# Relative logits of a convolution-attention layer: six of eight batches within the convolutions, two in the attention's prologue

### What is the reference?

```python
def rel_logits_1d(q, rel_k, h, w, perm):
    rel = jnp.einsum('bnxyd,md->bnxym', q, rel_k)
    rel = rel_to_abs(rel.reshape(B, NH * h, w, 2 * w - 1))
    rel = jnp.broadcast_to(rel.reshape(B, NH, h, w, w)[:, :, :, None], (B, NH, h, h, w, w))
    return jnp.transpose(rel, perm).reshape(B, NH, h * w, h * w)

def layer_0(x, ...):                          # x: group-normalised images
    conv_out = lax.conv_general_dilated(x, conv_w, (1, 1), 'SAME', ...) + conv_b      # 3 x 3, 192 channels
    kqv = jnp.einsum('bhwc,co->bhwo', x, qkv_w) + qkv_b                               # 8 heads of 8
    logits = jnp.einsum('bnid,bnjd->bnij', qf, kf)
    logits = logits + rel_logits_1d(qh, key_rel_w, ...) + rel_logits_1d(qh_t, key_rel_h, ...)
    weights = jax.nn.softmax(logits, axis=-1)
    attn = jnp.einsum('bnij,bnjd->bnid', weights, vf)
    ...
```

### Which lines change?

Two more batches, the first two of images 4 to 7 (`g` = 0), move into the convolutions of image 7; for that the order of units is written out for each of images 4 to 7. Batch 0 is computed between the first units of image 4, batch 1 later in image 4, batches 2 and 3 in images 5 and 6, batches 4 and 5 in image 7, where the queries of all images are known after both `kq` units. Batch 4 has its own buffer of two parts, laid over the buffers of the transposed image (`c_x_st`) and of the normalised image of even number (`c_y_even`). In the prologue two batches are left (`g` = 1); they come ahead of all logits, and their parts are written to the shared buffer, to half of `q_all` and to the third key buffer, so `a_hl` is gone. The prologue's stores stand between the loads: batch 0 of the two is stored behind group 0's loads, batch 1 behind group 1's. The loads of `va` move to the prologue, with semaphores of their own, the moves of the maxima go to ScalarE's DMA queue, and ScalarE fills the constant rows of group 1's keys after all its evictions. In the experts three semaphores are shared with others, with the same order of work.

```diff
@@ -84,11 +84,17 @@
         own = sb("c_own", [P, 2, GROUPS, HG])
         bd = sb("c_bd", [P, REL, HG])
 
-        xtok = sb("c_xtok", [P, TT, C])
-        xT = sb("c_xT", [P, KC, TOK])
+        x_st = sb("c_x_st", [P, FIRST, TOK], f32r)
+        xtok = bits(x_st[:, 0:2]).rearrange("p b n -> p (b n)").rearrange("p (t c) -> p t c", t=TT)
+        xT = bits(x_st[:, 2:4])
         y32 = sb("c_y32", [P, KC, TOK])
-        y_hi = [sb(f"c_y_hi{i}", [P, KC, HP, WP], f32r) for i in range(2)]
-        y_lo = [sb(f"c_y_lo{i}", [P, KC, HP, WP], f32r) for i in range(2)]
+        y_even = sb("c_y_even", [P, 2, KC, HP, WP], f32r)
+        y_odd = sb("c_y_odd", [P, 2, KC, HP, WP], f32r)
+        y_hi, y_lo = (y_even[:, 0], y_odd[:, 0]), (y_even[:, 1], y_odd[:, 1])
+        hl_hi = {r: hl[:, 0] for r in range(6)}
+        hl_lo = {r: hl[:, 1] for r in range(6)}
+        hl_hi[4] = x_st[:]
+        hl_lo[4] = y_even[:].rearrange("p a k y x -> p (a k y x)")[:, 0:FIRST * TOK].rearrange("p (b n) -> p b n", b=FIRST)
         st6 = sb("c_st6", [P, KC, 2, 6])
         cms = sb("c_cms", [P, 2, KC])
         cm2 = sb("c_cm2", [P, KC, 2])
@@ -120,18 +126,21 @@
         kqhi_ready, kq_ready, kq_stored = sem("c_kqhi"), sem("c_kq_s"), sem("c_kq_stored")
         va_turned, va_ready, va_stored = sem("c_va_turned"), sem("c_va_s"), sem("c_va_stored")
         q_ready, bd_ready = sem("c_q_s"), sem("c_bd_s")
-        rel_hi = sem("c_rel_hi")
-
-
-
+        rel_hi, even_stored = sem("c_rel_hi"), sem("c_even_stored")
+
+
+
+        RU = W // 4
         UNITS = [("kq", 0), ("conv0", 0), ("kq", 1), ("conv0", 1), ("v", 0), ("conv1", 0), ("v", 1), ("conv1", 1)]
-
-        UNITS_REL = UNITS[:5] + [("rel", 0), ("rel", 1), UNITS[5], ("rel", 2), ("rel", 3), UNITS[6], ("rel", 4), ("rel", 5),
-                                 UNITS[7], ("rel", 6), ("rel", 7)]
-        RU = len(UNITS_REL) - len(UNITS)
-        later = lambda b: isinstance(b, int) and b >= FIRST
-        units = lambda b: UNITS_REL if later(b) else UNITS
-        before = lambda b: FIRST * len(UNITS) + (b - FIRST) * len(UNITS_REL) if later(b) else b * len(UNITS)
+        rel = lambda r, first, end: [("rel", r * RU + n) for n in range(first, end)]
+        late = lambda r: rel(r, 0, 2) + UNITS[5:6] + rel(r, 2, 4) + UNITS[6:7] + rel(r, 4, 6) + UNITS[7:8] + rel(r, 6, 8)
+        EARLY = UNITS[0:1] + rel(0, 0, 3) + UNITS[1:2] + rel(0, 3, 6) + UNITS[2:3] + rel(0, 6, 8) + UNITS[3:5]
+        LAST = [("kq", 0), ("kq", 1), ("conv0", 0)] + rel(4, 0, 8) + UNITS[3:4] + rel(5, 0, 8) + UNITS[4:]
+        ORDER = [UNITS] * FIRST + [EARLY + late(1), UNITS[:5] + late(2), UNITS[:5] + late(3), LAST]
+        STORES_SOON = {FIRST: [0], B - 1: [4, 5]}
+        STORES_LATE = {FIRST: [1], FIRST + 1: [2], FIRST + 2: [3]}
+        units = lambda b: ORDER[b]
+        before = lambda b: sum(len(units(i)) for i in range(b))
         done = lambda b, what, t: before(b) + units(b).index((what, t)) + 1
         bank = lambda b, what, t: units(b).index((what, t)) % 4
         read = lambda b, what, t: before(b) // 4 + units(b).index((what, t)) // 4 + 2
@@ -191,6 +200,8 @@
                                 sp.dma_start(kq_d[b, g, part, kq], bits(buf[rows:rows + HG * DH])).then_inc(kq_stored, 16)
                     if ahead:
                         load(b + 2)
+                    for r in STORES_SOON.get(b, []):
+                        store_relative(b, r)
                     sp.wait_ge(unit_read[bank(b, "conv1", 1)], read(b, "conv1", 1))
                     sp.dma_start(mixT_d[b, 0], cst[:, 0, :]).then_inc(cst_stored, 16)
                     sp.dma_start(mixT_d[b, 1, 0:CONV_OUT - P], cst[0:CONV_OUT - P, 1, :]).then_inc(cst_stored, 16)
@@ -198,17 +209,24 @@
                     for g in range(GROUPS):
                         sp.dma_start(va_d[b, g].rearrange("p (t c) -> p t c", t=TT),
                                      va[:, :, HG * g:HG * (g + 1), :].rearrange("p t h c -> p t (h c)")).then_inc(va_stored, 16)
-                    if later(b):
-                        sp.wait_ge(unit_read[bank(b, "rel", RU - 1)], read(b, "rel", RU - 1))
-                        wh, g = (b - FIRST) % 2, (b - FIRST) // 2
-                        for part in range(2):
-                            sp.dma_start(rel_d[0:FIRST, g, wh, part].rearrange("b p n -> p b n"), bits(hl[:, part])).then_inc(rel_stored, 16)
+                    for r in STORES_LATE.get(b, []):
+                        store_relative(b, r)
+
+                def store_relative(b, r):
+
+                    n = r * RU + RU - 1
+                    sp.wait_ge(unit_read[bank(b, "rel", n)], read(b, "rel", n))
+                    wh, g, images = r % 2, r // 2 % 2, slice(0, FIRST) if r < 4 else slice(FIRST, B)
+                    for part, buf in enumerate((hl_hi[r], hl_lo[r])):
+                        sp.dma_start(rel_d[images, g, wh, part].rearrange("b p n -> p b n"), bits(buf)).then_inc(
+                            even_stored if r == 4 else rel_stored, 16)
 
                 for b in range(B):
                     image(b, b + 2 < B)
                 sp.wait_ge(kq_stored, KQ_DMAS * 16 * (B + 1))
                 sp.wait_ge(cst_stored, 32 * (B + 1))
                 sp.wait_ge(va_stored, 16 * GROUPS * (B + 1))
+                sp.wait_ge(even_stored, 32)
 
             @block.gpsimd
             def _(pool):
@@ -263,27 +281,31 @@
                 def image(b, s, prefetch):
                     if prefetch:
                         prep(b + 1)
-                    act.wait_ge(unit_read[bank(b, "kq", 1)], read(b, "kq", 1))
-                    act.wait_ge(kq_stored, (b + 1) * (KQ_DMAS * 16))
-                    nc.scalar.activation(kq_hi[:], kq32[:], ACT.Copy).then_inc(kqhi_ready, 1)
-                    nc.scalar.activation(q_all[DK:P, b, :], kq32[DK:P, :], ACT.Copy)
-                    act.wait_ge(kq_ready, b + 1)
-                    nc.scalar.activation(q_all[0:DK, b, :], bits(kq_lo[DK:P, :]), ACT.Copy).then_inc(q_ready, 1)
-                    if prefetch:
-                        spread(b + 1)
-                    for what, t in units(b)[units(b).index(("v", 0)):]:
-                        act.wait_ge(unit_done, done(b, what, t))
+                    for what, t in units(b):
                         u = bank(b, what, t)
-                        if what == "v":
+                        if what == "kq" and t == 1:
+                            act.wait_ge(unit_read[u], read(b, "kq", 1))
+                            act.wait_ge(kq_stored, (b + 1) * (KQ_DMAS * 16))
+                            nc.scalar.activation(kq_hi[:], kq32[:], ACT.Copy).then_inc(kqhi_ready, 1)
+                            nc.scalar.activation(q_all[DK:P, b, :], kq32[DK:P, :], ACT.Copy)
+                            act.wait_ge(kq_ready, b + 1)
+                            nc.scalar.activation(q_all[0:DK, b, :], bits(kq_lo[DK:P, :]), ACT.Copy).then_inc(q_ready, 1)
+                        elif what == "conv0" and t == 1 and prefetch:
+                            spread(b + 1)
+                        elif what == "v":
+                            act.wait_ge(unit_done, done(b, what, t))
                             nc.scalar.activation(vT[:, t * HALF:(t + 1) * HALF], acc[u][:], ACT.Copy).then_inc(unit_read[u], 1)
                             if t == 0 and prefetch:
                                 round_y(b + 1, 1 - s)
                         elif what == "conv1":
+                            act.wait_ge(unit_done, done(b, what, t))
                             nc.scalar.activation(c1lo[:, t, :], acc[u][DK:P, :], ACT.Copy).then_inc(c1lo_ready, 1)
-                        else:
-                            if t == 0 and b > FIRST:
-                                act.wait_ge(rel_stored, 32 * (b - FIRST))
-                            nc.scalar.activation(rel_target(hl[:, 0], (b - FIRST) % 2, t), rel_bank(u), ACT.Copy).then_inc(rel_hi, 1)
+                        elif what == "rel":
+                            r, n = t // RU, t % RU
+                            act.wait_ge(unit_done, done(b, what, t))
+                            if n == 0 and r in (1, 2, 3, 5):
+                                act.wait_ge(rel_stored, 32 * min(r, 4))
+                            nc.scalar.activation(rel_target(hl_hi[r], r % 2, n), rel_bank(u), ACT.Copy).then_inc(rel_hi, 1)
 
                 prep(0, first=True)
...
@@ -472,14 +495,15 @@
 
                 weights_split = {"kq": (w_split, 1), "conv0": (w0_split, KC), "v": (w_split, 2), "conv1": (w_split, 3)}
 
-                def relative(b, n, u):
-
-                    wh, g = (b - FIRST) % 2, (b - FIRST) // 2
-                    pe.wait_ge(q_ready, FIRST + 1)
+                def relative(t, u):
+
+                    r, n = t // RU, t % RU
+                    wh, g, images = r % 2, r // 2 % 2, slice(0, FIRST) if r < 4 else slice(FIRST, B)
+                    pe.wait_ge(q_ready, images.stop + 1)
                     pe.wait_ge(bd_ready, 2 * GROUPS)
```

(136 more changed lines are left out.)

### What did one profiled run look like?

The page is one execution under the profiler, slowest core; times in us unless marked ns, Lnnn a source line. Parts: engine busy times, 40 slices in busy tenths (PEclk is TensorE's granted clock), DMA queues, the critical chain, the costliest instruction groups (busy, mean ns, idle before and its releaser), DMA issues. The chain is left out here.

```text
span 2366.6 us, 28181 instructions
## 1 busy us (share of the span) xinstructions
PE 2171.2 (92%) x10536; PEld 1495.8 (63%) x10536; DVE 1337.5 (57%) x1977; ACT 1233.8 (52%) x2160; POOL 249.0 (11%) x260
## 2 busy tenths in 40 slices
PE   4999999947899999999999993799999996999997
PEld 3777888846545544455544431577777775888886
DVE  6223333225777777777777721466666653656565
ACT  1111222222377677777777772466666654656564
POOL 1000000010022221122211400000000000000000
PEclk7999999965699999999999997899999998999999
DMA  2322243386777667777667503323333116345331
GB/s 75 86 84 67 67 138 120 120 160 191 218 103 120 105 108 115 107 110 126 108 104 113 120 14 92 120 91 105 104 111 104 54 45 218 125 166 191 143 130 58
DMA packets 144951, 268.35 MB, mean 113 GB/s; under 512 B 24368, under 2 KB 88624, under 8 KB 140848
## 3 DMA queue, kind: packets, MB, share of 16 engines
q1 hardware_dynamic: 135824, 240.71, 42.4%
q0 software_dynamic: 7680, 25.17, 3.3%
q10 hardware_dynamic: 1312, 0.67, 0.1%
HBM read 156.60 MB, written 107.24 MB: 111 GB/s over the span
## 5 line engine op out<-in xcount | busy, mean ns | idle before, releaser
L642 DVE TENSOR_REDUCE a_nmax<-a_sm 128x1 f32<-128x1024 f32 x512 | 603.9, 1219 | 196.7 <-PE a_sm L662 196.7
L907 ACT ACTIVATE p_shared<-a_st 128x512 f32<-128x512 f32 x1024 | 556.7, 597 | 236.8 <-PE a_st L932 235.2
L947 PE MATMUL a_pv<-p_shared,a_va 128*32 128x512 f32 x2048 | 272.6, 604 | 0.9 <-ACT p_shared L907 0.9
L932 PE MATMUL a_st<-a_qf,a_kf 121*128 121x512 f32 x704 | 253.9, 438 | 10.2 <-ACT p_shared L907 8.0
L662 PE MATMUL a_sm<-a_kf,a_qf 120*128 120x512 f32 x704 | 218.5, 430 | 38.8 <-DMA a_kf<-kq_d 27.3
L932 PEld LDWEIGHTS a_st<-a_qf,a_kf 121*128 121x128 f32 x704 | 119.0, 188 | 208.1 <-ACT p_shared L907 197.2
L662 PEld LDWEIGHTS a_sm<-a_kf,a_qf 120*128 120x128 f32 x704 | 136.0, 203 | 76.8 <-issue 27.5
L1796 PE MATMUL x_h_ps<-x_v_hi,x_w 128*128 128x512 f32 x512 | 183.5, 400 | 0.0
L1810 PE MATMUL x_y_ps<-x_h_hi,x_w 128*128 128x512 f32 x512 | 181.1, 395 | 0.0
L1706 DVE SCALAR_TENSOR_TENSOR x_h_lo<-x_hid,x_wts,x_h_hi 128x512 fp32r<-128x512 f32 x128 | 95.8, 750 | 138.6 <-ACT x_h_hi L1667 138.5
L1663 ACT ACTIVATE x_hid<-x_h_ps,x_bias 128x512 f32<-128x512 f32 x128 | 88.2, 689 | 139.4 <-PE x_h_ps L1796 139.4
(11 more groups left out here) (251 smaller groups left out, 3608.5 us busy)
## 6 DMA issues: line engine op xcount, KB each, us to landing
x_w<-w_d SPq DMA_DIRECT2D x31, 1024.0 KB, 8.2
rel_d<-p_shared SPq DMA_DIRECT2D x12, 2048.0 KB, 11.7
a_qf<-rel_d SPq DMA_DIRECT2D x22, 512.0 KB
a_qf<-rel_d SPq DMA_DIRECT2D x44, 256.0 KB
c_xtok<-in_x SPq DMA_DIRECT2D x8, 1024.0 KB, 7.0
va_d<-c_va SPq DMA_DIRECT2D x16, 512.0 KB, 4.8
rel_d<-a_hl SPq DMA_DIRECT2D x4, 2048.0 KB, 19.8
a_va<-va_d SPq DMA_DIRECT2D x32, 256.0 KB
```

The source lines that it names most:

```text
L642: nc.vector.tensor_reduce(nmax[:, h, t:t + 1], sm[k % 2][:], axis=AX.X, op=ALU.max, negate=True).then_inc(sm_read, 1)
L907: nc.scalar.activation(probs[:, t % 2, h, half * HALF:(half + 1) * HALF], st[half][:], ACT.Exp).then_inc(exp_done, 1)
L932: nc.tensor.matmul(st[half][:], kf[j][0:ROW_M + 1, h, t * P:(t + 1) * P], qf[j][0:ROW_M + 1, h, 2 * t // TT, half * HALF:(half + 1) * HALF ...
L947: m = nc.tensor.matmul(pv[32 * h:32 * h + 32, cols], va[j][:, t, h, :], probs[:, t % 2, h, cols], start=t == 0, stop=t == TT - 1, skip_gro ...
```

### What were the times without the change?

| | |
|---|---|
| median of 3 executions | 2373.11 us (2370.45 to 2373.14) |
| the profiled execution | 2368.37 us, span 2366.6 us |
| mean granted clock of TensorE | 0.948 |
| TensorE busy (matmul, weight load) | 2171.2 us (92%), 1495.8 us (63%) |
| VectorE busy | 1337.5 us (57%) |
| ScalarE busy | 1233.8 us (52%) |

### What was expected?

TensorE, busy without a gap, bounds images 4 to 7; the prologue is bound by group 0's load and units, then maxima. Saving 54 us, adding 14 for units and 5 for waits gives -35 us: 2338 us, between 2320 and 2358 us.

### Did it help?

Run time went down by 1.6%.

The kernel after takes 2335.99 us (median of 4, 2329.80 to 2337.15), the kernel before on the same chip 2373.12 us (2370.45 to 2375.99). The ratio is 0.9838, with a 95% interval of 0.9817 to 0.9859. The stretch from there to the end differs by 4.4 us between the six profiles of this study (1737.3 to 1741.6 us), though its order of work is the same in the five kernels made from the change, and before it differs only in small things (the loads of `va` for the first two groups, a few waits).

A forecast was written before the change was run, and what follows sets the result against it.

The forecast's parts named there:

- Its sum: Whole kernel: prologue saving, added units and new waits, -54 + 14 + 5 = -35 us.
- 54 us were forecast: Attention's prologue: falls from 135 to 81 us, a saving of 54 us.
- 0.90 us for a unit there and 1.71 us in the prologue: Unit of relative logits: 0.90 us in the convolutions at full clock, 16 x 1.71 = 27 us in the prologue.
- The price in the convolutions: Images 4 to 7: two more batches of eight units cost 16 x 0.90 = 14.4 us, plus 5 us for waits.
- 5 us for new waits: Convolutions: ScalarE of image 4 waits for batch 0's store; 8 MB of stores precede image 7's last stores; 5 us.
- The load of the first group: Prologue: group 0's load, no longer sharing DMA engines with the last batch's store and group 1's queries, takes about 30 us.
- two things for the old 46 us: Old prologue: last batch's store and group 1's queries shared the full DMA engines with group 0's load; first maximum at 46 us.
- The maxima alone: Prologue after the first maximum: 36 maxima without units at 2.54 us for two, 46 us, and 3 us for transposes.
- The strongest way to a slower kernel: Stores hold the convolutions' end 20 us, group 0's load takes 46 us, group 1's comes 25 us late: about 2380 us.

### Why was the prediction right?

The forecast was 2338 us, faster with a chance of 0.94; the kernel took 2335.99 us. Its sum was -35 us; the medians differ by 37.1 us and the traces by 35.4 us at the start of the attention's main part. That it came out this close has some luck in it: the prologue gained 52.4 us where 54 us were forecast, the convolutions lost 17.0 us where 19.4 us were, and the two misses cancel.

**The main cause.** Work has left a prologue in which every us counts and goes where it costs less, and what stays in the prologue is ordered so that it hides behind the first load. The prologue, from its first load to the first exponential, fell from 135.0 to 82.6 us (-52.4), the convolutions ahead of it grew by 17.0 us. By parts of the change, each undone alone from the new kernel:

| undone alone | time | prologue | first maximum, us into it | rest of the prologue |
|---|---|---|---|---|
| nothing: the new kernel | 2335.99 us | 82.6 | 33.8 | 48.7 |
| two batches back from image 7 into the prologue | 2352.98 us | 115.1 | 66.2 | 48.8 |
| the last 4 MB store at the end of the convolutions | 2347.65 us | 94.7 | 45.8 | 48.9 |
| seven units between the logits instead of ahead of them | 2348.25 us | 92.7 | 34.5 | 58.1 |
| the old kernel | 2373.12 us | 135.0 | 46.2 | 88.8 |

Moving the two batches is worth 17.0 us; the store's early place 11.7 us; having no units between the logits 12.3 us by the medians and 10.1 us by the prologue. The three add up to 41 us by medians, a little above the whole of 37.1 us; each was measured by itself, with medians of four executions, and they needn't add up exactly. The old kernel took 2374.86 us beside these three and 2373.12 us beside the new one, so each of the three may be up to 1.7 us too large. The change is not only what its name says: with the two batches back in the prologue the kernel still took 21.9 us less than the old one beside it. More than half of the gain came with the new order of stores and units.

**A unit costs half as much in the convolutions.** The prediction put 0.90 us for a unit there and 1.71 us in the prologue. In the trace after, units of the last image's batch along y follow at 0.89 us with a granted clock of 1.00, and those of the prologue at 1.71 us with a granted clock of 0.50: TensorE paces both, at 2.4 and at 1.2 GHz. Only the batch along x in the last image is held back by its evictions: VectorE takes 1.08 us for each, and TensorE's last units there start 1.05 to 1.07 us apart, which costs 0.5 us over the batch. TensorE had been busy without a gap in the convolutions, and had stood idle for 7.7 us between the two stages. By the Trainium skill (TensorE: Matmul & The Clock Gate, Part 1) the gate knows these two states, and activity is what releases the half rate; the trace agrees as to the two levels, 0.50 and 1.00. Of the release it shows less: from 520 to 530 us TensorE was busy without a gap (the first number behind the 10.00) and the clock stayed at 0.50 (the last number but two).

```profile
520.00:530.00 10.00, 10.00 (x49) 10.00 (x49) 7.54 (x8) 4.85 (x6) 0.00 (x0) 0.50 0.99 81
```

**The price in the convolutions** was put at 14.4 us for 16 units and 5 us for new waits, 19.4 us together; it was 17.0 us. The waits were sized too large: 2.6 us are left for them, for the 0.5 us of the batch along x and for scatter. ScalarE did wait 6.2 us for the store of the first batch in image 4, but TensorE was busy throughout, since a convolution unit lay between the units of relative logits. With the two moved batches taken out again the convolutions were shorter by 14.7 us, that is 0.92 us for each unit; the other 2.3 us stayed, with as many units in the convolutions as in the old kernel, and belong to its new order there.

**The load of the first group** was expected after 30 us instead of 46, and the first maximum at 32 us, when the units would be through. It came at 33.8 us, and the order was the other way round: VectorE was through with the units 2.9 us earlier, and the load ended last. With only nine units ahead of the logits the first maximum came at 34.5 us, and with the 16 units left out altogether, and the prologue's first store issued 10 us earlier, at 36.0 us: the load sets it and the units are free. With nothing but the 4 MB store back at the end of the convolutions it came at 45.8 us. The prediction blamed two things for the old 46 us, that store and the loads of the second group. The store is shown. The loads of the second group are not: the 45.8 us were reached with these loads issued only 36 us into the prologue, but another 4 MB store was issued 22 us in there and 29 us in the old kernel, so whether the loads cost anything in the old order is open. The Trainium skill (DMA: Bandwidth & Descriptors, Issuing engines are not separate DMA queues) has all transfers run on the same 16 engines and interleave; the trace agrees in so far as the store delayed a load of other data: with the store back the engines were busy at 1.03 and moved 392 GB/s from 510 to 520 us, and the first maximum came 12 us later. All of these transfers were issued by SyncE, so what another issuing engine would change isn't seen here.

**The maxima alone** were put at 46 us and 3 us for transposes, 49 us; they took 48.7 us. With seven units between them they took 58.1 us, 1.34 us more for each unit.

**The strongest way to a slower kernel**, that stores of the last image hold up the convolutions' end and the second group's load comes too late, did not occur: SyncE's first load followed the `va` stores of image 7 by 6.9 us (503.62 to 510.52; 5.9 us before, 487.61 to 493.50), and VectorE had no idle time above 0.7 us from the first maximum to the end of the prologue, the second group's logits included.

### What carries over to other kernels?

A stage behind a barrier that starts with a load has a window that is free for work: fill it, and put no more than fits ahead of the first dependent step (16 units of 1.71 us were free in the 34 us until the first maximum, 32 units and a wait for a store moved that maximum to 66 us). Look also at what stands in the DMA queue when the stage begins: a 4 MB store issued 23 us earlier, in a place where nothing waited, was worth 12 us. Work that is paced by TensorE is cheapest where that engine already runs without gaps, even though it has no idle time there: its price is its own length at full clock.

### What did the runs show of the hardware?

An eviction from PSUM of 128 x 512 elements takes ScalarE 0.60 us into contiguous rows (`p_q_all`, the second batch of the new prologue) and 1.04 us where neighbouring elements go 128 bytes apart (`p_shared`, its first batch), 0.90 to 0.97 us where several follow without a gap; on VectorE it is 0.69 us and 1.0 to 1.2 us (8.67 us for eight in a row). In the convolutions this held the batch along x back by 0.5 us, a small part of the price that the forecast took no account of. By the Trainium skill (Advanced Engine Details and Errata, Memory Cachelines) SBUF works in lines of 16 bytes, and an access that goes to another line each time pays for it; the trace agrees, with 1.04 us against 0.60 us, though no run here changed the stride alone; the old kernel's eviction into `p_shared` in its prologue, for a batch along y, took 0.60 us.

A product with 128 columns and weights of its own starts every 0.11 us at a granted clock of 1.00 and every 0.21 us at 0.50 (eight to a unit of 0.89 and 1.71 us).
